# New loads, a split first norm, orders given outright, and causal masks written by row group

**Profile.** One profiled execution on the slowest core, in us unless ns is written; L12 is line 12 of the kernel. 1 busy time (PEld: TensorE's weight loads), 2 busy tenths in 40 slices (PEclk: granted clock), 3 DMA queues, 4 the chain that ended last, 5 costly groups with the idle time before them and its releaser, 6 DMA issues.

```text
span 214.5 us, 5236 instructions; the slowest of 8 cores (213.4 to 214.5 us)
## 1 busy us (share of the span) xinstructions
PE 206.9 (96%) x1932; PEld 130.3 (61%) x1936; DVE 170.2 (79%) x394; ACT 138.5 (65%) x290; POOL 55.4 (26%) x114
## 2 busy tenths in 40 slices
PE   7996999999999999999999999999999999999993
PEld 2454898867755535344564456545466455699993
DVE  4776997448898989998989999999999945157582
ACT  2455742463164969759589878789789679732950
POOL 2473672258204101101101300105207111011600
PEclk9999999999999999999999999999999999999999
DMA  5994000000004222000000000000000000000103
GB/s 105 256 286 131 0 5 0 0 3 2 0 3 127 73 96 69 3 0 3 0 3 0 3 5 2 3 0 3 0 0 3 0 5 5 0 3 32 65 3 101
DMA packets 8481, 7.49 MB, mean 35 GB/s; under 512 B 1704, under 2 KB 8456, under 8 KB 8456
## 3 DMA queue, kind: packets, MB, share of 16 engines
q1 hardware_dynamic: 8456, 7.14, 11.6%
HBM read 5.10 MB, written 2.04 MB: 33 GB/s over the span
## 4 chain that ended last, share of the span: by engine, by line
PE 87%; DMA 4%; DVE 3%; SPq 3%; issue 1%
PE banks L1216 25%; PE banks L1413 17%; PE banks L1357 14%; PE banks L1307 11%; PE banks L1370 10%; DMA w_f<-w_down 4%; PE banks L1424 3%; PE banks L1271 2%; PE banks L1390 2%; SPq L778 2%; PE banks L1329 1%; PE banks L1381 1%; DVE maxima_own L1165 1%; SPq L770 1%; PE banks L1398 1%
## 5 line engine op out<-in xcount | busy, mean ns | idle before, releaser
L1011 ACT ACTIVATE probs<-banks 128x512 f32<-128x512 f32 (+1 forms) x160 | 78.3, 570 | 13.3 <-PE banks L1370 9.0
L1165 DVE TENSOR_REDUCE maxima<-banks 128x1 f32<-128x512 f32 (+3 forms) x128 | 66.7, 582 | 3.8 <-PE banks L1370 2.0
L1216 PE MATMUL banks<-x_hi,w_hi 128*128 128x512 f32 (+1 forms) x120 | 41.5, 364 | 0.1
L1216 PE MATMUL banks<-x_lo,w_hi 128*128 128x512 f32 (+1 forms) x120 | 39.5, 349 | 0.4 <-issue 0.4
L1413 PE MATMUL banks<-probs,v_aug 128*32 128x256 f32 (+3 forms) x576 | 38.8, 385 | 0.1
L896 POOL TENSOR_TENSOR h_lo<-h_sb,h_hi 128x512 fp32r<-128x512 f32 (+1 forms) x24 | 27.2, 1155 | 34.8 <-ACT h_hi L968 34.8
L1357 PE MATMUL banks<-k_rows,q_rows 30*128 30x512 bf16 (+3 forms) x192 | 29.0, 329 | 0.0
L1165 DVE TENSOR_REDUCE maxima_own<-banks 128x1 f32<-128x256 f32 (+2 forms) x64 | 27.1, 481 | 1.3 <-PE banks L1370 0.9
L1357 PE MATMUL banks<-q_rows,k_rows 30*128 30x256 bf16 (+3 forms) x288 | 27.9, 273 | 0.0
L1216 PEld LDWEIGHTS banks<-x_hi,w_hi 128*128 128x128 f32 x120 | 22.7, 189 | 4.2 <-issue 0.9
L1307 PE MATMUL banks<-w_hi,h_hi 128*128 128x256 f32 x96 | 24.6, 292 | 0.0
(11 more groups left out here) (96 smaller groups left out, 263.7 us busy)
## 6 DMA issues: line engine op xcount, KB each, us to landing
out<-x SPq DMA_DIRECT2D x4, 256.0 KB, 2.2
rows_dram<-qk_parts SPq DMA_DIRECT2D x6, 144.0 KB, 2.3
w_f<-w_gate SPq DMA_DIRECT2D x3, 256.0 KB, 6.1
w_f<-w_up SPq DMA_DIRECT2D x3, 256.0 KB, 6.3
w_f<-w_down SPq DMA_DIRECT2D x3, 256.0 KB, 9.3
x<-x_in SPq DMA_DIRECT2D x4, 128.0 KB, 2.9
x<-x_in SPq DMA_DIRECT2D x1, 512.0 KB, 7.6
q_rows<-rows_dram SPq DMA_DIRECT2D x4, 128.0 KB
```

The lines of the kernel that those rows point to most:

```text
L1011: nc.scalar.activation(probs[:, unit % PROBS, j, 0:n], bank(("S", a, u, j))[:, 0:n], ACT.Exp).then_inc(exp_done, 1)
L1165: last = nc.vector.tensor_reduce(to, bank(("MX", a, u, j))[:, o:o + n], AX_X, ALU.max)
L1216: op = nc.tensor.matmul(to, stationary, moving, start=(first and k == 0), stop=(last and k == len(ops) - 1))
```

**Timings so far.**

- time, median of 3 runs: 218.1 us (217.46 to 230.44)
- the profiled execution: 216.36 us, span of its slowest core 214.5 us
- spans of the cores: 213.4 to 214.5 us
- TensorE (PE) busy: 206.9 us, 96%
- VectorE (DVE) busy: 170.2 us, 79%
- ScalarE (ACT) busy: 138.5 us, 65%
- GpSimd (POOL) busy: 55.4 us, 26%
- granted TensorE clock: 1.00 in every stretch
- chain that ended last: PE 87%, DMA 4%, DVE 3%, SP's queue 3%

**Task.**

```python
def ffn(x):                                  # x: b, 1024, 256; weights are int32 in [-127, 127]
    gate, up = x @ (w_gate / 127).T, x @ (w_up / 127).T          # hidden 768
    return (silu(gate) * up) @ (w_down / 127).T

def attn(x):                                 # 16 heads; q3 and k3 have 3 channels a head, v has 16
    q3, k3, v = heads(x @ wq), heads(x @ wk), heads(x @ wv)
    q_on_dir, k_on_dir = einsum('bhtd,hd->bht', q3, head_dirs), einsum('bhtd,hd->bht', k3, head_dirs)
    scores = q3 @ k3.T * scale + q_on_dir[..., :, None] * k_on_dir[..., None, :]
    scores = where(tril(ones(t, t)), scores, -inf)               # causal
    return merge(softmax(scores) @ v) @ wo

x = x + 0.5 * ffn(layernorm(x))
x = x + attn(layernorm(x))
x = x + 0.5 * ffn(layernorm(x))
```

**Change tried.** What it does, in the order of the diff:

- The order of every engine is a list of kinds written out in the source; the scheduler that chose by ranks is gone, and a model only assigns the banks along the given order.
- x is loaded in four pairs of tiles, and the pieces of the weights are loaded alternately from the queues of SyncE and ScalarE. The host lays out x, the weights and the output by partition, so that each partition's part of a load is one run (2 KB for x and for the nine pieces).
- The transposes and copies of the first norm are made in two turns of two tiles.
- Ahead of the branch, four G and three U products may begin instead of three and three. The warming products are 16 + 4 instead of 22 + 12.
- The masks: MXK and SK are now four products each, one for each stretch of 32 columns of the block, with a 32-row stationary (`steps`) and a 32x32 moving (`edges`), in the row group of the head's own scores. GpSimd builds both tiles in rows 0 to 31, and a transfer (TD) copies them to the other three row groups. MXK and SK stand in the order where it says, not directly behind their scores, and have semaphores of their own.
- The last range's feed-forward sums its two tiles in two banks, and its residual and its store are made tile by tile.

```diff
-PREFIX = 3
+PREFIX = (4, 3)
-WARMING = (22, 12)
+WARMING = (16, 4)
+PAIR = 2
+TURNS = (2, 1, 1, 1, 1, 1, 1)
...
+FETCH = {("x", 0): "LW", ("x", 1): "LA", **{key: "LW" if n % 2 == 0 else "LA" for n, key in enumerate(WEIGHTS)},
+         ("x", 2): "LW", ("x", 3): "LW"}
...
-PRIORITY = {
...
+ORDER = {
+    "tensor": (
+        "WU XT*4 WU G U G*3 U FS U BR U G*2 U*2 D*3 XT D*5 XT D*4 G*3 U G U G XT*2 U QK G U*3 RR*2 D*2 MX*4 "
+        "MXK*4 D*3 MX*4 MXK*4 D*5 RR D*2 RR MX*4 MXK*4 RR*2 V*2 RR*2 MT MX*3 MXK*2 MX MXK XT*2 S MXK SK MX "
+        "MXK MX MXK MX S SK MXK MX V MX MXK MX*2 MXK*3 MX QK S MX SK MX MXK S MX S MXK*2 SK MXK SK V MX S MXK "
...
+    "sync": (
+        "LW*3 TD LW*5 LS SV*6 LD*8 OUT*5"
+    ),
...
+        def fetch(eng, n, j):
+
+            if n == "x":
+                s = slice(PAIR * j, PAIR * (j + 1))
+                eng.dma_start(x[:, s, :], x_in[:, s, :]).then_inc(loaded["x", j], 16)
+            else:
+                eng.dma_start(piece(w_ints, n, j), (w_gate, w_up, w_down)[n][:, j, :]).then_inc(loaded[n, j], 16)
...
+                elif kind == "TD":
+
+                    sp.wait_ge(masks_done, 6)
+                    for j in range(1, HPG):
+                        r = slice(ROWS * j, ROWS * (j + 1))
+                        sp.dma_start(steps[r, :, :, :], steps[0:ROWS, :, :, :]).then_inc(masks_spread, 16)
+                        sp.dma_start(edges[r, :, :], edges[0:ROWS, :, :]).then_inc(masks_spread, 16)
...
+            def emit_masks(run):
+
+                if any(key[1] == 0 for key in run):
+                    pe.wait_ge(masks_done, 6)
+                    pe.wait_ge(masks_spread, 16 * 2 * (HPG - 1))
+                for step in range(HPG):
+                    for kind, a, u, j in run:
+                        of_s = kind == "SK"
+                        r, cols = slice(ROWS * j, ROWS * (j + 1)), slice(ROWS * step, ROWS * (step + 1))
+                        masks = (EXPS if of_s else MAXS)[a // NG][u][1]
+                        every = masks[-1] - masks[0] if len(masks) > 1 else 1
+                        blocks = bank((kind[:-1], a, u, j)).rearrange("p (a n) -> p a n", n=P)
+                        edge = edges[r, int(of_s):int(of_s) + 1, :].broadcast_to([ROWS, len(masks), ROWS])
+                        last = nc.tensor.matmul(blocks[:, masks[0]:masks[-1] + 1:every, cols], steps[r, int(of_s), step, :],
+                                                edge, start=False, stop=(step == HPG - 1))
+                        if step == HPG - 1:
+                            last.then_inc((scores_masked if of_s else max_masked)[j], 1)
...
-                elif kind in ("MXK", "SK"):
-
-                    a, u, j = k
-                    masks = (MAXS if kind == "MXK" else EXPS)[a // NG][u][1]
-                    mask, ready = (future, max_ready) if kind == "MXK" else (past, scores_ready)
-                    if a == 0 and u == 0:
-                        pe.wait_ge(masks_done, 2)
-                        pe.wait_ge(idents, 3)
-                    step = masks[-1] - masks[0] if len(masks) > 1 else 1
-                    blocks = bank((kind[:-1], a, u, j)).rearrange("p (a n) -> p a n", n=P)
-                    nc.tensor.matmul(blocks[:, masks[0]:masks[-1] + 1:step, :], ident_bf[:, :],
-                                     repeated(mask, len(masks)), start=False, stop=True).then_inc(ready[j], 1)
...
+                    tiles, summed = slice(lo, lo + 2), bank(("D", q, 0, h))
+                    if q == NQ - 1:
+                        tiles, summed = slice(lo + i, lo + i + 1), down(q, h, i)
...
-        "w_gate": np.asarray(L0_ffn_w_gate).T, "w_up": np.asarray(L0_ffn_w_up).T,
-        "w_down": np.asarray(L0_ffn_w_down).T,
+        "w_gate": in_pieces(np.asarray(L0_ffn_w_gate).T), "w_up": in_pieces(np.asarray(L0_ffn_w_up).T),
+        "w_down": by_partition(np.asarray(L0_ffn_w_down).T).reshape(P, PIECES, CHUNK),
```

More of the change, by code:

```diff
@@ L63 @@
 X0 = sums_before([hi - lo for lo, hi in TILES])
+PAIR = 2
+TURNS = (2, 1, 1, 1, 1, 1, 1)
+XT0 = sums_before([KC * n for n in TURNS])
+XL0 = sums_before([KC * TURNS[norm_of(q)] for q in range(NQ)])
 HALVES = [(TILES[norm_of(q)][1] - TILES[norm_of(q)][0]) // 2 for q in range(NQ)]
@@ L73, in cols_of, with turn, turn_cols @@
     return (hi - lo) * P
+def turn(norm, s):
+    tiles = cols_of(norm) // P // TURNS[norm]
+    return s * tiles, (s + 1) * tiles
+def turn_cols(norm, s):
+    lo, hi = turn(norm, s)
+    return slice(lo * P, hi * P)
 def span(r):
@@ L259 @@
     WINDOW, ENOUGH, DRAIN = 3413.0, 0.365, 100.0
-    ROW_SHARE = 30 / 128
+    ROW_SHARE, NEXT_ROWS = 30 / 128, 7.0
+    MODES = {"S": "rows", "MX": "rows", "SK": "rows", "MXK": "rows", "PV": "cols"}
     def __init__(self):
-        self.cost, self.after, self.banks, self.frees, self.rank = {}, {}, {}, {}, {}
+        self.cost, self.after, self.banks, self.frees = {}, {}, {}, {}
         self.lag = {}
@@ new lines, in ordered @@
+    def ordered(self, engine):
+        queues = {kind: iter(tasks) for kind, tasks in self.queues[engine].items()}
+        out = []
+        for word in ORDER[engine].split():
+            kind, _, times = word.partition("*")
+            out += [next(queues[kind]) for _ in range(int(times or 1))]
+        return out
+    def run(self):
+        order = {engine: self.ordered(engine) for engine in self.queues}
+        self.start, self.work, self.paces = {}, {}, {}
+        self.ready_at, self.taken = {}, {}
+        self.bank_free = [0.0] * BANKS
+        self.free = {engine: 740.0 for engine in order}
+        self.mode, self.row_free, self.pool_busy = None, [0.0] * HPG, []
+        at = {engine: 0 for engine in order}
+        others = [engine for engine in order if engine != "tensor"]
+        while any(at[engine] < len(order[engine]) for engine in order):
+            did = True
+            while did:
+                did = False
+                for engine in others:
+                    while at[engine] < len(order[engine]) and self.elsewhere(engine, order[engine][at[engine]]):
+                        at[engine] += 1
+                        did = True
+            if at["tensor"] < len(order["tensor"]):
+                key = order["tensor"][at["tensor"]]
+                assert self.on_tensor(key), key
+                at["tensor"] += 1
+        self.end = max(self.ready_at.values())
+        return order, self.taken
@@ new lines, in earliest, with done, elsewhere @@
+    def earliest(self, key):
+        return max([self.ready_at.get(d, math.inf) for d in self.after[key] if self.engine_of[d] != "tensor" or
+                    self.engine_of[key] != "tensor"], default=0.0)
+    def done(self, key, at):
+        self.ready_at[key] = at + self.lag[key]
+        for source, _ in self.frees[key]:
+            for b in self.taken[source]:
+                self.bank_free[b] = self.ready_at[key]
+    def elsewhere(self, engine, key):
+        at = max(self.free[engine], self.earliest(key))
+        if at == math.inf:
+            return False
+        if key[0] == "NO":
+            for begun, ended in self.pool_busy[:-4:-1]:
+                at = ended if begun <= at < ended else at
+        if engine == "gpsimd":
+            self.pool_busy.append((at, at + self.cost[key]))
+        self.start[key], self.free[engine] = at, at + self.cost[key]
+        self.done(key, self.free[engine])
+        return True
@@ new lines, in pace, with worked @@
+    def pace(self, at):
+        w = int(at // self.WINDOW)
+        if w not in self.paces:
+            self.paces[w] = 2.0 if self.work.get(w - 1, 0.0) < self.ENOUGH * self.WINDOW else 1.0
+        return self.paces[w]
+    def worked(self, at, cost, share):
+        while cost > 1e-9:
+            w, p = int(at // self.WINDOW), self.pace(at)
+            piece = min(cost * p, (w + 1) * self.WINDOW - at + 1e-6)
+            self.work[w] = self.work.get(w, 0.0) + piece / p * share
+            cost -= piece / p
+            at += piece
+        return at
@@ new lines, in on_tensor @@
+    def on_tensor(self, key):
+        mode = self.MODES.get(key[0], "full")
+        at = self.free["tensor"]
+        if self.mode not in (None, mode):
+            at = max([at] + (self.row_free if self.mode == "rows" else [])) + self.DRAIN
+        banks = sorted(range(BANKS), key=self.bank_free.__getitem__)[:self.banks[key]]
+        at = max([at, self.earliest(key)] + [self.bank_free[b] for b in banks])
+        if at == math.inf:
+            return False
+        self.taken[key] = banks
+        for b in banks:
+            self.bank_free[b] = math.inf
+        self.mode = mode
+        if mode == "rows":
+            self.free["tensor"] = at + self.NEXT_ROWS
+            at = max(at, self.row_free[key[3]])
+            self.start[key] = at
+            self.row_free[key[3]] = self.worked(at, self.cost[key], self.ROW_SHARE)
+            self.done(key, self.row_free[key[3]])
+        else:
+            self.start[key] = at
```

(162 more changed lines are left out.)

321 lines of the change are left out of this document (111 added, 210 removed), and 108 rows, old and new, of tables (ORDER, PRIORITY).

**Forecast.** TensorE was taken to bound the kernel from 19 to 211 us; 218.1 less 3.5 ahead, 3 in the masks and 0.5 behind gave 211.1 us. Predicted 211.0 us, range 204 to 219.

**Effect.** Run time went down by 2.7%.

The change made the kernel faster: 212.1 us, median of 4 runs (211.75 to 214.67). The ratio to the kernel before is 0.973, with an interval of 0.968 to 0.978: about 5.9 us of 218. The ratios and mean spans in this document leave out runs more than 1.5% above their kernel's fastest, up to 243 us for the kernel before; in the longest the cores of a die, or of both, show a lower granted clock.

What follows compares the result with a forecast made beforehand.

Steps and rivals of the forecast that it cites:

- three terms of the sum: Gains forecast before, inside and behind TensorE's long stretch in the chain of waits: 3.5, 3 and 0.5 us off 218.1 us.
- Masks, forecast 3 us: Inside TensorE's stretch: 704 small products take 21 us, as much as 176 before; less waiting at switches saves 3 us.
- the wait at the switch: On TensorE, between row products and full masks: say 80 waits of 0.04 to 0.1 us go, taken as 3 us.
- Ahead of the branch, forecast 3.5 us: Front of the kernel: faster loads bring the branch to 14.5 us instead of 18.0; VectorE cannot finish before 13 us.
- the chain is the loads: Front: w_down's last piece lands at 16.2 us, and only then come the integer maxima, flag and branch.
- the piece issued at 6.95 us: Front loads: taken as the last piece of w_down, behind thirteen others of one queue, landing 9.26 us later.
- Two queues issue in half that time: Front loads: two queues halve the issue time of one queue, where earlier pieces cost 0.4 to 0.5 us each.
- should move faster than the present 260 to 290 GB/s: Front loads: runs of 2 KB, where rows of w_gate and w_down had 1 KB, should exceed that rate.
- The end, forecast 0.5 us: Behind TensorE's stretch: halving the last residual saves 0.35 of 0.69 us, the smaller store a little; together 0.5 us.
- The warming products that go (14) lie in idle time: Ahead of TensorE's long stretch: the 14 removed warming products fall in idle time; no term in the sum for them.
- The way to the other side: Masks: a fixed cost near 50 ns per small product makes them 35 us, ending at 224 us; slower overall given 0.13.

**Why the prediction was near in time and off in its steps.**

The forecast was 211.0 us and the kernel took 212.1. That it came near is in part luck: of the three terms of the sum (3.5 us ahead of the branch, 3 us in the masks, 0.5 us at the end) the largest did not come, and parts that were in no term made up for it.

The main cause of the outcome: the causal masks no longer take the whole array, and the order of the work is made for it. Put alone into the kernel before, the masks by row group gave 1.3% and 1.4% in two builds (215.7 and 215.3 us where before took 218.6). The kernel with the new orders, the split first norm, the row-group masks and the split last residual, but with the old loads, took 212.0 us, 3.1% under; so orders, norm and tail bring another 1.6 to 1.8%, on top of the masks. The same new orders with whole-array masks, gathered behind the scores, took 226.4 us, 3.4% more than the kernel before: made that way, they pay only with the row-group masks. How the 1.6 to 1.8% divides among orders, norm, warming and tail was not tried.

Where it was won shows when every core's span is cut at its flag's product, the last product that TensorE makes ahead of the branch (worked out from the starts in the profiled executions):

| | flag's product, mean us | from there to the end, us | the same, cores with 3.4 us or more at the half clock behind the flag |
|---|---|---|---|
| kernel before | 17.3 | 196.4 to 196.7 | none |
| row-group masks alone, two builds | 18.3 | 192.6 to 192.9 | 193.7 to 194.8 |
| the change | 17.3 | 191.2 to 192.9 | 195.4 (one core, 6.8 us) |
| the change, copies of the mask tiles behind the loads | 16.9 | 190.6 to 191.3 | none |
| the same with the old loads | 18.6 | 190.6 to 190.9 | 191.1 (one core) |
| the change with whole-array masks | 17.9 | 204.3 to 205.8 | 204.9 to 206.1 |

Behind the flag, at full clock, the masks are worth 3.8 us, and orders, norm and tail another 1.8 once the copies stand behind the loads; in the change itself they hold up the last x, and about a microsecond of that is lost. Ahead of the flag the change won nothing.

A further part was in no term either. In 48 of 104 core readings in the timed runs of the kernel before, the mean clock was about 0.992, and such a core spans 216.2 us against 214.4; the slowest of the eight was one of these in all 13 runs. In the change both kinds of core span the same (209.3 and 209.1 us), and in its profile the 3.4 us at half lie ahead of the branch, where TensorE waits. By these spans, as an estimate, up to 1.8 us of the 5.9 is a fall of the clock that no longer costs. Where it lay in the timed runs of the kernel before no trace shows, and what moved it was not isolated.

- Masks, forecast 3 us by "the wait at the switch". The mechanism was right: 704 small products took 18.9 us of TensorE's path where 176 large ones took 18.7, and what went was the switch: a mask behind a score started 219 ns after it in the kernel before and 36 ns after. The Trainium skill, TensorEngine Tiling (Array Packing), Key Properties, says that a change of the tiling mode drains TensorE; the trace agrees, with 219 ns from a row-group score to a whole-array mask. The term was mis-sized twice, in opposite directions, so that its 3 us against the measured 2.8 to 3.2 are luck. The switch was read at one place as 0.04 to 0.1 us, and of 80 switches the low end was taken; the traces show 73 of them at 187 ns more than one score behind another (219 less 32). Of that not all went, as a mask directly behind a score of its own row group still starts 65 ns after it, and 7.9 us were saved on TensorE. And TensorE's saving was taken as the kernel's, though VectorE was 95% busy (38.0 of 40 us from 90 to 130 us): with the masks alone, its row maxima rose from 2.7% to 42% of the chain from 50 to 130 us, and about 3 us of the 7.9 reached the time. The same page (PSUM Bottleneck) warns that after a fourfold speedup of TensorE the copy out of PSUM may become the bottleneck; here the row maxima, which read the scores from PSUM, were it after a far smaller one.
- Ahead of the branch, forecast 3.5 us with the flag at 14.5 us. It failed: the flag's product starts at 17.3 us in the mean of the cores, as in the profile before (17.3). The step that failed is "the chain is the loads", with 3.5 us taken off because the loads come sooner: it left out a second chain nearly as late as the loads, through the first norm and the products begun ahead of the branch. Even with the copies of the mask tiles moved behind the loads and every maximum ready on time, the chain of core 5 is: first load of x until 4.6 us, first norm, transposes, and then 18 begun products before the flag's, which TensorE reaches at 15.6:

```profile
0.74 3.88 DMA x<-x_in
...
7.89 1.38 DVE xn L1098 x4
9.27 0.59 DVE int_max L1036
9.86 1.34 DVE x_lo L1107 x4
11.20 0.04 issue
11.24 4.40 PE banks L1216 x18
15.64 0.13 PE banks L1307 x2
```

  And two things of the change itself held it back: the loads of x in pairs land later (the first statistics start at 5.2 us on core 5, 3.1 in the profile before), and the six copies, 0.6 us of queue each, delay the third w_gate, two of w_down and two of x; the last x lands at 18.4 us, behind the flag's product. With the copies out of the way, the new loads brought 1.7 us at the branch, half of what was forecast, and kept them: 208.1 us against 209.4 in the mean of the core spans. In the slowest core, which is the time, it was 211.4 against 212.0 us with overlapping intervals, as the cores then start further apart. One reading of the lines was off and moved nothing: the piece issued at 6.95 us was the second of three of w_down, behind twelve others, and not the last.
- "Two queues issue in half that time", and runs of 2 KB "should move faster than the present 260 to 290 GB/s": the first half is right, 322 against 151 GB/s from 3 to 6 us. The second is not: both layouts run at about 300 GB/s once enough is issued (299 with the new runs; 339 in the kernel before from 12 to 15 us). The Trainium skill, DMA: Bandwidth & Descriptors (Issuing engines are not separate DMA queues), says that a second issuing engine saves only issue time; the trace agrees, with the sooner start and the same rate of about 300 GB/s behind it.
- The end, forecast 0.5 us: the residual fell from 0.69 to 0.42 us; with the store it was not measured by itself.
- The orders and the split norm stood in no term. With the tail they carry 1.6 to 1.8%, as said.
- "The warming products that go (14) lie in idle time" held for the time: with six of them put back the kernel took 212.3 us. They had held up the clock, though: without them four of eight cores ran 3.4 us at half ahead of 25 us, with them one.
- The way to the other side, a fixed cost near 50 ns for each small product, did not come: taken from the products of probabilities and v, it was the cost of another shape. Masks in different row groups start 15 to 19 ns apart. Its sum was off as well: 218.1 less 3.5 and 0.5, plus 14, is 228 us and not 224.

One caution on reading: the profiled execution of the kernel before took 216.36 us, while its timed runs gave 217.5 to 219.2. Its flag's product started at 17.3 us, and in the three other kernels with those loads at 18.3 to 18.6, and all its cores had the full clock there, which about half of the cores in its timed runs had not. Its front may have been early by up to a microsecond; a comparison of two single profiles cannot tell a gain of that size.

**What to carry to other kernels.**

Before pricing small products by their number, look for the change of shape between neighbours: here one switch from row-group scores to a whole-array mask cost 187 ns more than another score, as much as six scores in a row at 32 ns each, and four times as many mask products in the row groups cost TensorE no more than the whole ones (18.9 against 18.7 us). When an engine is made faster, read the busy share of the next one in the same stretch first: with 5% of slack on VectorE, less than half of TensorE's saving reached the time (about 3 of 7.9 us) while the order stayed as it was. And a front that waits for loads can have a second chain close behind: follow the chain as it would be with the loads there before taking their time off. Where the time is that of the slowest of eight cores, look at all of them: the new loads won 1.3 us in the mean of the spans and little in the slowest.

**What the runs showed of the hardware that was not expected.**

- 32 x 32 and 32 x 64 mask products in rotating row groups start 15 to 19 ns apart, against 84 to 85 ns for whole-array masks of 128 or 256 columns.
- The 32 ns between scores is a mean. In long rows of scores of 256 columns four start 6 to 7 ns behind one another, and the next four 90 to 100 ns later.
- Gathered scores start 52 ns apart where interleaved ones start 32 ns apart. That neighbours in one row group wait for each other would explain it, but is not shown: it was read from the run with whole masks alone and not isolated.
- The granted clock fell from 2.4 to 1.2 GHz for 3.4 us, between 18 and 24 us, on most cores of both kernels in which only the masks of the attention were changed, thirty microseconds before any mask runs, and on none in the profile of the kernel before. In both, TensorE had waited for a flag about 1 us later than in that profile. The timed runs of the kernel before had a fall of the same size on about half of their cores (mean clock 0.992 in 48 of 104, and 1.8 us more), so the ratios of these two kernels hide no such gain: with like clocks, masks alone span 210.6 against 214.4 us and 212.6 against 216.2.
- The same 3.4 us at half cost 1 to 2 us where they fell at the flag or just behind it (spans of 211.9 to 213.5 us against 210.6 to 211.0 in the kernels with the masks alone) and nothing where they fell ahead of the branch (one core, 210.8).
